# Token routing of 22 tiles placed inside the last attention tiles, list rows numbered by three engines

**Profiler page.** The page is one execution under the profiler, slowest core; times in us unless marked ns, Lnnn a source line. Parts: engine busy times, 40 slices in busy tenths (PEclk is TensorE's granted clock), DMA queues, the critical chain, the costliest instruction groups (busy, mean ns, idle before and its releaser), DMA issues. The chain is left out here.

```text
span 1492.3 us, 34506 instructions
## 1 busy us (share of the span) xinstructions
PE 1432.7 (96%) x10676; PEld 1383.5 (93%) x10677; DVE 1152.5 (77%) x1922; ACT 775.3 (52%) x1359; POOL 1117.9 (75%) x985
## 2 busy tenths in 40 slices
PE   3999999999999999999999999989899999999994
PEld 3999999999999999999999999989899999999994
DVE  3999999999999999999999999968444454444442
ACT  5656665666566656675666566510333433443341
POOL 6998999899989998999899989615355555555552
PEclk9999999999999999999999999999999999999997
DMA  6666776777676767676767676536589999999984
GB/s 203 202 223 214 225 217 220 218 220 218 218 223 215 218 219 224 213 212 225 216 222 215 222 212 226 178 131 169 135 193 250 259 249 234 251 270 223 228 176 72
DMA packets 114345, 315.49 MB, mean 211 GB/s; under 512 B 25152, under 2 KB 25664, under 8 KB 114304
## 3 DMA queue, kind: packets, MB, share of 16 engines
q1 hardware_dynamic: 93728, 239.96, 51.8%
q0 software_dynamic: 20576, 75.04, 22.6%
HBM read 215.66 MB, written 100.86 MB: 212 GB/s over the span
## 5 line engine op out<-in xcount | busy, mean ns | idle before, releaser
L542 DVE TENSOR_REDUCE oT<-z 128x128 f32<-128x1280 f32 x256 | 380.5, 1486 | 8.9
L643 PE MATMUL Y<-kvhi,t_hi 128*128 128x288 f32 x1280 | 382.8, 299 | 0.0
L644 PE MATMUL Y<-kvlo,t_hi 128*128 128x288 f32 x1280 | 377.9, 295 | 0.0
L645 PE MATMUL Y<-kvhi,t_lo 128*128 128x288 f32 x1280 | 377.3, 295 | 0.0
L315 POOL TENSOR_TENSOR kvlo<-kv,kvhi 128x1152 fp32r<-128x1152 f32 x128 | 341.0, 2689 | 0.0
L298 POOL TENSOR_TENSOR kv<-cT 128x768 f32<-128x768 f32 x128 | 238.5, 1864 | 8.6 <-DMA cT<-in_c 8.6
L643 PEld LDWEIGHTS Y<-kvhi,t_hi 128*128 128x128 f32 x1280 | 240.9, 188 | 0.6
L644 PEld LDWEIGHTS Y<-kvlo,t_hi 128*128 128x128 f32 x1280 | 241.1, 188 | 0.0
L645 PEld LDWEIGHTS Y<-kvhi,t_lo 128*128 128x128 f32 x1280 | 241.0, 188 | 0.0
L525 DVE TENSOR_TENSOR z<-Y,qT 128x512 f32<-128x512 f32 x256 | 176.9, 691 | 28.9 <-PE Y L645 17.0
L1264 PE MATMUL GU<-wt_hi,xu_hi 128*128 x568 | 170.4, 300 | 0.0
(11 more groups left out here) (178 smaller groups left out, 3339.1 us busy)
## 6 DMA issues: line engine op xcount, KB each, us to landing
cT<-in_c SPq DMA_DIRECT2D x32, 768.0 KB, 8.1
t_hi<-khi SPq DMA_DIRECT2D x64, 384.0 KB, 3.8
t_lo<-klo SPq DMA_DIRECT2D x64, 384.0 KB, 5.1
u_hi<-kshi SPq DMA_DIRECT2D x64, 320.0 KB, 5.9
u_lo<-kslo SPq DMA_DIRECT2D x64, 320.0 KB, 6.9
x_nat<-in_x SPq DMA_DIRECT2D x32, 512.0 KB, 4.2
out<-x_new SPq DMA_DIRECT2D x32, 512.0 KB, 4.9
normed<-n SPq DMA_DIRECT2D x32, 512.0 KB, 7.6
```

What stands on the lines that cost most here:

```text
L542: nc.vector.tensor_reduce(oT[p][:, 2 * r:2 * r + 2, h * IB:(h + 1) * IB], view(z[s][:], [[ZC, 2], [2, IB], [2 * IB, ZS], [1, 2]]), AX.XY, ...
L643: nc.tensor.matmul(out, w_hi[:, w], m_hi[:, c, :], start=start, stop=False)
L644: nc.tensor.matmul(out, w_hi[:, w], m_lo[:, c, :], start=False, stop=False)
L645: return nc.tensor.matmul(out, w_lo[:, w], m_hi[:, c, :], start=False, stop=stop)
```

**Timings so far.**

| What | Value |
|---|---|
| time, median of 3 | 1497.64 us (1496.67 to 1497.68) |
| the profiled execution's own time, its span | 1494.09 us, 1492.3 us |
| TensorE busy, VectorE busy in the span | 96%, 77% |
| the attention's last operation ends, the second block's first starts | 994.13 us, 994.42 us |
| the first gather's issue, the first slot's first matmul | 1036.82 us, 1043.62 us |
| transfers of the last two attention stores, issue to landing | 2.6 us, 2.7 us |

**Computes.**

```python
# 8 x 512 rows of x with 1024 elements; ctx is both k and v; heads of 8
y   = causal_conv(k_i * v_j, ssm_kernel) + D * (k_i * v_j)     # per head, all pairs i, j
x   = x + tanh(g_xattn) * sum_i(y_ij * layernorm(x)_i)
n   = layernorm(x)                                             # 4096 tokens = 32 tiles of 128
s   = softmax(n @ G)                                           # 8 experts
w   = top-2 of s, kept at their experts, zero elsewhere
out = sum_e w_e * ((silu(n @ gate_e) * (n @ up_e)) @ down_e + (n @ A_e) @ B_e)
x   = x + tanh(g_ffn) * out
```

**Change tried.** The routing of tiles 0 to 21 is taken out of the second block. Its steps go, one for each tile, into VectorE's work of attention tiles 24 to 30 (numbered from 0), with Exp on ScalarE in tile 25 and the count on TensorE in tile 29. The list matmuls now take "is this row, times the token's number" as one operand and a plain "is this slot" as the other. The numbered rows of the early tiles are made at the end of the attention, 28 by ScalarE (Square, then Relu) and 16 by VectorE, in the buffers of the last tile's operands; those of the ten late tiles are made in the second block, by ScalarE, VectorE and GpSimd. The second block routes ten tiles. The transfers that pack LoRA matrices stand at the end of SyncE's part of the first block, ahead of all weight loads; the early tiles' weights are stored from there too, ahead of the last tile's two stores. Counts of dummy matmuls differ, and a Silu on one column stands ahead of the slots.

```diff
+TE = 22
+TG = -(-TE // GT)
+TL = NT - TE
...
+def split_places(nc, eng, routed, part, done):
+    V = nc.vector
+    V.tensor_copy(routed.block_i[:, :, part], routed.place[:, :, part]).then_inc(routed.split, 1)
+    eng.wait_ge(routed.split, done + 1)
+    V.tensor_scalar(routed.row_i[:, :, part], routed.block_i[:, :, part], P - 1, None, ALU.bitwise_and).then_inc(routed.split, 1)
+    eng.wait_ge(routed.split, done + 2)
+    V.tensor_scalar(routed.block_i[:, :, part], routed.block_i[:, :, part], P.bit_length() - 1, None,
+                    ALU.logical_shift_right).then_inc(routed.split, 1)
+    V.tensor_copy(routed.row[:, :, part], routed.row_i[:, :, part]).then_inc(routed.cast, 1)
+    eng.wait_ge(routed.split, done + 3)
+    V.tensor_copy(routed.block[:, :, part], routed.block_i[:, :, part]).then_inc(routed.blocks, 1)
+
+ROWS = [(c, t) for c in range(2) for t in range(TE)]
+LATE = [(c, t) for c in range(2) for t in range(TE, NT)]
+ACT_ROWS, DVE_ROWS = ROWS[:28], ROWS[28:]
+ACT_LATE, DVE_LATE, POOL_LATE = LATE[:8], LATE[8:16], LATE[16:]
+
+def number_rows(engine, routed, constants, rows, done):
+    for c, t in rows:
+        ins = engine.tensor_scalar(routed.numbered(c, t), constants.iota[:], routed.row[:, c, t:t + 1],
+                                   constants.number[:, t:t + 1], ALU.is_equal, ALU.mult)
+    ins.then_inc(done, 1)
+
+def square_rows(nc, routed, constants, squares, rows, done):
+    for n, (c, t) in enumerate(rows):
+        ins = nc.scalar.activation(squares[:, n, :], constants.iota[:], ACT.Square, bias=routed.row[:, c, t:t + 1], scale=-1.0)
+    ins.then_inc(done, 1)
+
+def clip_rows(nc, routed, constants, squares, rows, done):
+    for n, (c, t) in enumerate(rows):
+        ins = nc.scalar.activation(routed.numbered(c, t), squares[:, n, :], ACT.Relu, bias=constants.number[:, t:t + 1],
+                                   scale=-2.0 * TOKENS)
+    ins.then_inc(done, 1)
...
+                eng.wait_ge(weighted, 1)
+                eng.dma_start(weight_d[:, early], routed.weight[:, early]).then_inc(routed.weight_out, 16)
...
+                for e in range(E):
+                    weights.pack(eng, whi_d, bhi_d, e)
+                    weights.pack(eng, wlo_d, blo_d, e)
...
+                def route_early():
+                    eng.wait_ge(routed.gate_done, 1)
+                    nc.gpsimd.memset(weights.lb[:].bitcast(F32), 0.0).then_inc(weights.lb_zero, 1)
+                    nc.gpsimd.memset(routed.weight[:, late], 0.0).then_inc(routed.cleared, 1)
+                    eng.wait_ge(sums_done, 1)
+                    nc.gpsimd.tensor_tensor(product[:], routed.scores[:, early], routed.chosen[:, early].bitcast(F32),
+                                            ALU.mult).then_inc(product_done, 1)
...
+                def square(n):
+                    if n > 1:
+                        eng.wait_ge(routed.rows_act, n - 1)
+                    square_rows(nc, routed, constants, apart[:, n % 2 * 4:n % 2 * 4 + 4], ACT_ROWS[4 * n:4 * n + 4], row_squares)
+                def clip(n):
+                    eng.wait_ge(row_squares, n + 1)
+                    clip_rows(nc, routed, constants, apart[:, n % 2 * 4:n % 2 * 4 + 4], ACT_ROWS[4 * n:4 * n + 4], routed.rows_act)
+                def body(i, p, k, first=False, last=False, weigh=False):
                     take_common(2 * i, 0)
+                    if weigh:
+                        eng.wait_ge(less_done, 1)
+                        nc.scalar.activation(routed.scores[:, early], routed.scores[:, early], ACT.Exp).then_inc(early_exp, 1)
...
+                    if last:
+                        eng.wait_ge(routed.cast, 1)
+                        eng.wait_ge(xt_ready, NT)
+                        square(0)
+                        eng.wait_ge(y_ready, 8 * NT - 4)
+                        clip(0)
...
+                for n in range(1, len(ACT_ROWS) // 4, 2):
+                    square(n)
+                    square(n + 1)
+                    clip(n)
+                    clip(n + 1)
                 take_small(NT - 2)
                 root2(NT - 1, 1)
                 normalize2(NT - 1, 1)
                 high_n2(NT - 1)
+                nc.scalar.activation(dcol[:], epsc[0:NH, :], ACT.Exp)
+                eng.wait_ge(weight_zero, 1)
+                eng.wait_ge(product_done, 1)
+                nc.scalar.mul(routed.weight[:, early, 0:E], product[:], routed.gate[:, 0:1]).then_inc(weighted, 1)
                 take_small(NT - 1)
...
+                def less_than_best():
+                    link(V.tensor_reduce(best[:], logits[:, early], AX.X, ALU.max))
+                    V.tensor_tensor(sc, logits[:, early], tokens(best[:]), ALU.subtract).then_inc(less_done, 1)
+                def scale():
+                    eng.wait_ge(early_exp, 1)
+                    link(V.tensor_reduce(best[:], sc, AX.X, ALU.add))
+                    link(V.reciprocal(best[:], best[:]))
+                    link(V.tensor_tensor(sc, sc, tokens(best[:]), ALU.mult))
+                def choose(c):
+                    src, oh = (sc, left[:])[c], routed.one_hot[:, c, early]
+                    link(V.tensor_reduce(best[:], src, AX.X, ALU.max))
+                    link(V.tensor_tensor(mark[:], src, tokens(best[:]), ALU.is_equal))
+                    link(V.tensor_tensor(mark[:], mark[:], constants.order[:].rearrange("p (o e) -> p o e", o=1)
+                                         .to_broadcast([P, TE, E]), ALU.mult))
+                    link(V.tensor_reduce(best[:], mark[:], AX.X, ALU.max))
+                    link(V.tensor_tensor(oh, mark[:], tokens(best[:]), ALU.is_equal))
+                def choose_first():
+                    choose(0)
+                    link(V.scalar_tensor_tensor(out=left[:], in0=routed.one_hot[:, 0, early], scalar=-2.0, in1=sc,
+                                                op0=ALU.mult, op1=ALU.add))
+                def choose_second():
+                    choose(1)
+                def count():
+                    link(V.tensor_tensor(routed.chosen[:, early], routed.one_hot[:, 0, early], routed.one_hot[:, 1, early], ALU.add))
+                    eng.wait_ge(chosen_zero, 1)
+                    with nc.allow_low_precision("counts up to 32 are exact"):
+                        link(V.tensor_reduce(groups[:], routed.chosen[:, 0:TG * GT].bitcast(F32).rearrange("p (g t) e -> p g e t", t=GT), AX.X, ALU.add), "chosen")
+                        V.tensor_reduce(routed.sums[:], groups[:].bitcast(F32).rearrange("p g e -> p e g"), AX.X, ALU.add).then_inc(sums_done, 1)
+                def pick_counts(i):
+                    eng.wait_ge(y_ready, 8 * i + 1)
+                    eng.wait_ge(early_counted, 1)
+                    link(V.tensor_tensor(ranked[:], routed.one_hot[:, :, early],
+                                         CNT[:, 0:TE * E].rearrange("p (o t e) -> p o t e", o=1, e=E).to_broadcast([P, 2, TE, E]), ALU.mult))
+                def place():
+                    link(V.tensor_reduce(routed.place[:, :, early], ranked[:], AX.X, ALU.add))
+                    split_places(nc, eng, routed, early, 0)
+                    link(V.tensor_tensor(routed.before[:], constants.iota[:, 0:E].rearrange("p (o e) -> p o e", o=1).to_broadcast([P, E, E]),
+                                         constants.iota[:, 0:E].rearrange("p (e o) -> p e o", o=1).to_broadcast([P, E, E]),
+                                         ALU.is_lt))
+                def body(i, p, k, first=False, last=False, route=None, picks=False):
                     if not first:
                         total(i - 1, 1 - p, 1, 3)
+                    if picks:
+                        pick_counts(i)
...
+                    if route is not None:
+                        route()
...
+                body(NT - 8, 0, NT // 2 - 4, route=less_than_best)
+                body(NT - 7, 1, NT // 2 - 4, route=scale)
+                body(NT - 6, 0, NT // 2 - 3, route=choose_first)
+                body(NT - 5, 1, NT // 2 - 3, route=choose_second)
+                body(NT - 4, 0, NT // 2 - 2, route=count)
+                body(NT - 3, 1, NT // 2 - 2, picks=True)
+                body(NT - 2, 0, NT // 2 - 1, route=place)
                 body(NT - 1, 1, NT // 2 - 1, last=True)
                 total(NT - 1, 1, 1, 3)
+                number_rows(nc.vector, routed, constants, DVE_ROWS[:4], routed.rows_dve)
                 residual(NT - 1, 1)
                 take_lr(NT - 2)
+                number_rows(nc.vector, routed, constants, DVE_ROWS[4:9], routed.rows_dve)
                 invert2(NT - 1)
+                number_rows(nc.vector, routed, constants, DVE_ROWS[9:], routed.rows_dve)
                 low_n2(NT - 1)
                 take_lr(NT - 1)
...
+                def count():
+                    eng.wait_ge(sums_ready, 2)
+                    eng.wait_ge(es, step_at["chosen"])
...
+                def body(i, p, first=False, last=False, counts=False):
                     shared(i, 0)
```

(170 more changed lines are left out.)

258 lines of the change are left out of this document (137 added, 121 removed).

**Outcome.** Run time went up by 0.9%.

The changed kernel takes 1510.88 us, median of 4 (1509.03 to 1514.39), against 1497.66 us before: 1.009 times, 95% interval 1.0076 to 1.0105. It is slower by 13.2 us. The profiled executions lie 16.7 us apart in span (1509.0 and 1492.3 us): that of the kernel before was 3.6 us quicker than its median.

The account below looks back on a forecast made before the run. TensorE was taken to set the attention's pace, VectorE following closely, and a serial VectorE chain the end between the blocks. The terms -18.7 - 1.3 + 13.9 + 3 + 1.5 gave -1.6 us, thus 1496 us, range 1486 to 1506.

Parts of the forecast that it names:

- Routing shorter by 18.7 us: Second block's serial VectorE chain up to the token list: 41.2 us shrinks to 22.5 with ten tiles left, 18.7 us less.
- The table for Silu, 1.3 us: Silu table load, 1.28 us on the chain between the blocks, is done ahead: 1.3 us less.
- The block's end held up by transfers, 13.9 us: End of first block: sixteen packing issues (10.3 us) and delayed last stores open the second block 13.9 us later.
- The attention 3 us longer: Attention tiles: about 9 us of early routing on VectorE, about 1 us of counting on TensorE; 3 us more.
- The clock, 1.5 us: Before the second block: TensorE idles some 14 us, may get a lower clock, dummy matmuls take 1.5 us more.
- The forecast's strongest way to the slower side: Attention: routing bursts stall TensorE 1 us or more a tile, clock stays low into the count; 1504 us (slower: 0.33).

**Why the prediction was wrong.**

The forecast was 1496 us, no change to speak of, from a sum of five terms: the second block's routing 18.7 us shorter, the table for Silu loaded ahead of the slots 1.3, the first block's end held up 13.9 longer, the attention 3 longer, the clock 1.5. The kernel took 1510.88 us, 13.2 more than before. The cause is two costs that together (35.3 us in the profiled executions) outweigh the gain (18.7): the attention became 19.0 us longer, mostly because VectorE's added routing steps stood still beside GpSimd's work (some 15 us of 23.5), and the first block's end was held up for 16.3 us more by transfers. The held-up end was foreseen; the attention's lengthening was forecast at 3 us, and those 16 us are what the forecast missed by.

- **Routing shorter by 18.7 us: right in size, in part for another reason.** From the second block's first operation to the token list it took 23.8 us for 41.2, 17.4 less. Ten tiles' operations took 0.24 us where those of 32 tiles took 0.42. But some 7.7 us of the 41.2 were holds: VectorE's row and slot comparisons, both inputs in SBUF, took 4.21 and 4.47 us where they began beside GpSimd's products and 2.28 and 2.56 us where GpSimd was idle as they began. The prediction took the long ones as work.
- **The table for Silu, 1.3 us: right.** From the first slot's matmul to the end it took 1.28 us less.
- **The block's end held up by transfers, 13.9 us: right, a little short.** The wait grew from 0.3 to 16.6 us. The two stores landed 4.5 and 3.9 us after their issue (2.6 and 2.7 before), so the first of the sixteen packing transfers was issued 4.7 us after the attention's last operation, where 2.9 were forecast; the sixteen took 10.9 us, 0.68 apart, where 10.3 were forecast. (The forecast's landing at 997 and its 10.3 us, for 16 x 0.64 = 10.2, make 1007.3 and not 1008.3; the 1.0 us has no source there, and 1.0 us did pass between the last packing and the second block.) With the sixteen packings moved into the second block the wait was 5.5 us; with the early weights' store behind the last tile's stores as well, 0.6 us, and the kernel took 1492.47 us beside 1496.92 before (0.9972 times, 0.9961 to 0.9982). So without this wait the change makes the kernel faster, the longer attention included.
- **The attention 3 us longer: this step failed, it was 19.0 us.** The estimate took VectorE's routing steps at the length of their work, about 9 us, and set them against an idle time of 1.8 us a tile. The work was about that, an estimated 8.6 us, but not how long it took, nor the room for it.
  - The steps were held up. They lasted 23.5 us in six tiles (3.7, 4.6, 4.0, 5.1, 2.3 and 3.8 us). Against their unheld lengths (0.34 us for most, 8.6 us in all) some 15 us of that is standing still: a tensor_tensor with both inputs in SBUF took 3.34, 3.95 and 3.60 us while GpSimd worked off its run of tensor_tensor operations. With one operand in PSUM the same steps took 0.34 us beside the same GpSimd work, and the attention's last residual sum came 7.75 us earlier. One such operation added to the kernel before was held in all thirty tiles (0.98 to 3.75 us); ninety tensor_reduce of the same size and place were not (0.32 to 0.33 us).
  - The slack was smaller. Seven unheld operations added to each tile of the kernel before, 1.7 us, lengthened a tile by 0.99 us, three by 0.03: about 0.7 us is free at this place, not 1.8. With six tiles that gives 23.5 - 6 x 0.7 = 19.3 us, which is what those tiles lost. The run with operands in PSUM bears the reckoning out: its steps lasted 11.4 us and the waits added ahead of them 4.0, which gives 15.4 - 4.2 = 11.2 us, and its last residual sum came 11.4 us later than in the kernel before. Without holds it would have been 8.6 - 4.2 = 4.4 us by the same reckoning, an estimate; no run took away all holds.
- **The clock, 1.5 us: the drop came, most of its cost did not.** Behind the wait, in which TensorE did nothing, the granted clock was 0.50, the lower of its two levels, and the thirty dummy matmuls took 5.57 us for 3.85 at full clock, but the whole routing took 23.8 us for 23.3 in the run without the wait: 0.5 us. In the attention the stalls brought the granted clock down for short stretches as well (0.67 from 838 to 842, 0.64 from 874 to 878). In the two tiles concerned TensorE was busy for 31.6 and 31.2 us, for 29.7 in a tile before; what that adds within the 19.0 us was not isolated.

The mechanism that was missed is stated in the Trainium skill, "SBUF — State Buffer", section "Who interferes with whom": a VectorE instruction with two SBUF inputs contends with a GpSimd instruction that reads SBUF, as its second input comes through the read interface that the two share, while tensor_reduce never does. This case's traces agree: the tensor_reduce steps took 0.33 to 0.34 us beside GpSimd's work, and none of the 128x176 steps with one operand in PSUM was held (0.34 to 0.35 us). In the attention of the kernel before nothing could show the hold, as all of VectorE's large two-input operations there read one operand from PSUM; its second block did show it (4.47 us for 2.56). The same section counts copy, cast and tensor_scalar between SBUF buffers among the operations that can take the shared ports; a cast of 44 elements took 2.25 us in one run and a shift 1.77 us in the changed kernel.

The forecast's strongest way to the slower side named stalls of TensorE of 1 us or more a tile and came to 1504 us. The place was right and the size too small: the six tiles grew by 1.5 to 4.4 us each. No cause for such a size stood in the forecast, though the kernel before had it in its trace, in the second block's comparisons.

**What to carry to other kernels.**

Before small VectorE work is put into a stretch where GpSimd is busy, look at where its operands lie: if both are in SBUF, price it at up to the length of GpSimd's run of operations, not at its own, or keep one operand in PSUM (here at the price of a wait of 0.66 us a tile for the bank). Where one form of operation has two lengths in a trace, the longer one is not its work. Idle time summed over a tile is not slack at one place in it; add a few harmless operations there and see how many are free. And a transfer put at the end of a block delays the whole block by its issue time and by all that its engine waits for ahead of it: moving the sixteen packing transfers into the second block and one store behind two others was worth 17.7 us here (from 13.2 us slower than the kernel before to 4.4 us faster). No run joined this with the operands in PSUM.

**What was not expected of the hardware.**

- A held VectorE operation can wait through several GpSimd operations in a row. One of 0.34 us began at 799.90 and ended at 803.85, past four of them (the last ended at 803.65). In other tiles it got through after one: 1.0 us in most tiles of the run with one tensor_tensor added to the kernel before, for example from 382.70 to 383.71, just after GpSimd's operation that ended at 383.51. The Trainium skill, "SBUF — State Buffer", section "🔬 SBUF: two separate sides", tells of a wait until the other engine's instruction has ended; the trace shows that it can be the end of a whole run of them, and the measurement decides. What decides between one and the whole run stays open: both kinds began at the same point of GpSimd's product (1.03 and 1.07 us into it).
- GpSimd's long operations did not slow down for it: its 128x768 product took 1.80 to 1.94 us in the changed kernel and 1.80 to 1.91 in the kernel before.
- GpSimd took 6.03 us for four tensor_scalar of 128x128 in the second block, where VectorE took 1.62 us for six of the same form at about the same time.
